# Moving one low part ahead of a normalisation's root on GpSimd, and two ScalarE steps by one relu, in a decoder layer

### What does this kernel compute?

```python
x = _layernorm(x + attention(x))
x = _layernorm(x + convolution_gate(x, ctx))
# the part that the change touches
gate = xt @ wg
top_val, top_idx = jax.lax.top_k(gate, 4)
gs = softmax(top_val); gs_eff = 1 + gs - stop_gradient(gs)
h = relu(einsum('nd,ehd->neh', xt, w1))
out_all = einsum('neh,eoh->neo', h, w2)
out = einsum('nk,nko->no', gs_eff, take_along_axis(out_all, top_idx))
x = _layernorm(x + out)
```

### What was edited?

Three moves in two engines' lists; no operation is added or removed.

- GpSimd: the Newton step and offset of the first pair (p = 0) stood behind the low part of tile 15 and `gates_apart(1)`. They now stand behind the low part of tile 16, the first of the third pair. Those of the second and third pairs stay behind tiles 23 and 28.
- ScalarE: the logarithm and the guess for the second pair stood ahead of relu 21, and stand ahead of relu 22.
- ScalarE: the final norm of the first pair stood behind relu 17, and stands behind relu 18. That of the second stays behind relu 25.

```diff
-ROOT_AT, GUESS_AT = 7, 5
+ROOT_AT, GUESS_AT = 7, 6
 LAST_ROOT_AT, LAST_GUESS_AT = 4, 4
@@ ScalarE
                 relu(k, k % E)
                 if k == 2 * E:
                     gate_exponent(1)
-                if k % E == 1 and k > E + 1:
+                if k in (2 * E + 2, 3 * E + 1):
                     final_norm(k // E - 2)
@@ GpSimd
                 split_hidden(k, k % E)
                 if k == E + 7:
                     gates_apart(1)
-                p = k // E
-                if k % E == (ROOT_AT if p < B // 2 - 1 else LAST_ROOT_AT):
+                p = (k - 1) // E if k <= 2 * E else k // E
+                if k == 2 * E or k > 2 * E and k % E == (ROOT_AT if p < B // 2 - 1 else LAST_ROOT_AT):
                     inverse_roots(B + 1 + p, ROOT_ONE * B + ROOT_MANY * p, 2)
                     final_offsets(p - 1)
```

### Where does the old version spend its time?

How to read it: one execution, slowest core, us unless ns; L and a number is a source line. 1 busy time by engine, 2 the same in 40 slices (tenths; PEclk the granted TensorE clock), 3 DMA queues, 4 the chain that set the end, 5 groups by cost and what they waited for, 6 DMA issues and landing times.

```text
span 191.1 us, 4279 instructions
## 1 busy us (share of the span) xinstructions
PE 179.2 (94%) x1296; PEld 137.1 (72%) x1296; DVE 152.4 (80%) x357; ACT 110.2 (58%) x442; POOL 123.9 (65%) x183
## 2 busy tenths in 40 slices
PE   7799999999999999899999999899999999899960
PEld 6566677777777777556666665457999999899950
DVE  0465758688888888995899999999799976996883
ACT  3278989998989897853242000045345783555530
POOL 2032454649494949698879999898554566747540
PEclk9999999999999999999999999999999999999997
DMA  4499930300000004211132332310000000101011
GB/s 128 150 266 373 403 120 5 116 26 2 0 2 3 0 5 115 106 35 52 54 95 90 91 109 87 107 58 0 0 3 0 0 5 2 57 3 48 7 55 55
DMA packets 10900, 13.53 MB, mean 71 GB/s; under 512 B 1536, under 2 KB 9856, under 8 KB 10496
## 3 DMA queue, kind: packets, MB, share of 16 engines
q1 hardware_dynamic: 10224, 13.02, 21.1%
q10 hardware_dynamic: 656, 0.27, 0.6%
HBM read 12.24 MB, written 1.05 MB: 70 GB/s over the span
## 4 chain that ended last, share of the span: by engine, by line
PE 67%; DVE 16%; issue 5%; ACT 3%; DMA 2%; POOL 2%; DVEq 2%; ACTq 0%; POOLq 0%
PE bank L1113 8%; PE bank L1305 8%; PE bank L1121 7%; PE bank L1307 7%; PE bank L1306 7%; DVE z L790 6%; PE bank L1076 6%; PE bank L1177 5%; DVE vT L799 5%; PE bank L1135 5%; PE bank L1156 3%; PE bank L1097 3%; DMA bqk_sb<-in_bqk 2%; ACT probs L289 2%; PE bank L1178 2%
## 5 line engine op out<-in xcount | busy, mean ns | idle before, releaser
L289 ACT ACTIVATE probs<-bank,bound 128x128 f32<-128x128 f32 x128 | 45.5, 383 | 4.7 <-DVE bound L733 4.2
L1177 PE MATMUL bank<-kv,toep_sb 128*128 128x512 f32 x64 | 33.1, 598 | 0.9 <-DVE z L790 0.9
L504 POOL TENSOR_TENSOR kv<-vT,ctx_c 128x512 f32<-128x512 f32 (+1 forms) x32 | 33.5, 1079 | 0.0
L618 POOL TENSOR_TENSOR hT_lo<-probs,hT_hi 128x256 fp32r<-128x256 f32 x32 | 23.4, 741 | 13.8 <-PE bank L1307 7.3
L733 DVE TENSOR_REDUCE bound<-bank 128x4 f32<-128x512 f32 x32 | 20.6, 686 | 12.8 <-PE bank L1113 12.8
L458 POOL TENSOR_TENSOR kM<-kT,const_sb 128x512 f32<-128x512 f32 x15 | 15.8, 1054 | 22.5 <-ACT kT L270 14.9
L289 ACT ACTIVATION_READ_ACCUMULATOR probs<-bank,bound 128x1 f32 x128 | 28.4, 222 | 0.0
L980 DVE SCALAR_TENSOR_TENSOR x_sb<-bank,weight,x_sb 128x256 f32<-128x256 f32 x58 | 24.5, 475 | 4.2 <-PE bank L1307 4.2
L1178 PEld LDWEIGHTS bank<-kv,toep_sb 128*128 128x128 f32 x64 | 12.2, 190 | 15.3 <-issue 15.3
L790 DVE TENSOR_TENSOR z<-bank,ctx_c 128x512 f32<-128x512 f32 x32 | 21.2, 683 | 1.3 <-PE bank L1178 0.3
L410 ACT ACTIVATE probs<-bank 128x256 f32<-128x256 f32 x32 | 12.2, 381 | 16.7 <-PE bank L1307 16.6
(11 more groups left out here) (126 smaller groups left out, 416.3 us busy)
## 6 DMA issues: line engine op xcount, KB each, us to landing
toep_sb<-in_toep SPq DMA_DIRECT2D x32, 128.0 KB, 2.0
ffn_sb<-in_ffnT SPq DMA_DIRECT2D x2, 1024.0 KB, 8.9
xT_sb<-in_xT SPq DMA_DIRECT2D x8, 128.0 KB, 6.5
x_sb<-in_x SPq DMA_DIRECT2D x1, 1024.0 KB, 9.2
ctx_r<-in_ctx_rows SPq DMA_DIRECT2D x1, 1024.0 KB, 11.8
ctx_c<-in_ctx_cols SPq DMA_DIRECT2D x1, 1024.0 KB, 11.6
out<-x SPq DMA_DIRECT2D x7, 128.0 KB, 1.7
w_sb<-in_WT SPq DMA_DIRECT2D x2, 256.0 KB, 4.1
```

What stands on the lines that cost most here:

```text
L289: ins = nc.scalar.activation(probs[:, c, t, r * S:(r + 1) * S], ps_heads[c][t][:, r * S:(r + 1) * S], ACT.Exp, bias=bound[:, c, t, r:r + 1 ...
L504: nc.gpsimd.tensor_tensor(kv[:, slot].rearrange("p (m j i) -> p m j i", i=CH, j=CH), at(vT).unsqueeze(2).to_broadcast(shape), at(ctx_c).un ...
L1177: mm(ps_conv[slot][:], near, kv[:, slot], start=True, stop=False)
```

### What were the times without the change?

| | before |
|---|---|
| median of three runs | 192.79 us (192.57 to 194.32) |
| profiled execution, its own time | 193.14 us |
| span of its trace | 191.1 us |
| mean granted TensorE clock | 0.993 of full speed |
| TensorE (PE) busy | 179.2 us, 94% of the span |
| VectorE (DVE) busy | 152.4 us, 80% |
| GpSimd (POOL) busy | 123.9 us, 65% |
| ScalarE (ACT) busy | 110.2 us, 58% |
| shares of the chain that ended last | PE 67%, DVE 16%, issue 5%, ACT 3%, POOL 2% |

### What happened to the run time?

The edit hardly moved the run time (-0.46%).

| | before | after |
|---|---|---|
| median, 20 runs of each | 193.07 us (192.43 to 194.32) | 192.17 us (191.91 to 193.73) |
| ratio after to before | | 0.9954, 95% interval 0.9939 to 0.9968 |
| profiled execution, its own time | 193.14 us | 191.91 us |
| span of its trace | 191.1 us | 189.8 us |
| TensorE busy | 179.2 us, 94% | 179.7 us, 95% |

A forecast was written before the change was run, and what follows sets the result against it. TensorE was taken to set the end, its one clear stop ahead of expert 16; expert 17 comes 0.78 us earlier, less some 0.1 for a slow first product, net 0.7: 192.79 - 0.7 = 192.1 us, range 191.5 to 192.8.

The forecast's parts named there:

- the prediction's first step: TensorE ahead of expert 16: low part 16 runs before root and offset, so expert 16 starts 0.89 us earlier, without a stop.
- That the gain lasts to the end: From expert 17 to the tail: the order stays the old one, so the 0.7 us gain should reach the end.
- the way to a slower end: GpSimd ahead of low part 17: root and offset twice as long put expert 17 1.1 us later than before, 193.9 us.
- what is given back at expert 17: TensorE at expert 17: wanted at 164.33, it starts at about 164.56 behind low part 17, 0.78 us earlier than before.
- The slow first product: TensorE behind the stop at expert 17: a first product of 0.39 against 0.28 us costs some 0.1 us.
- protective part: ScalarE: norm behind relu 18 keeps hidden 20 from being held; logarithm one relu later keeps relu 21 from being held; unpriced.
- the variance to come as late as before: Second pair's variance on ScalarE: ends at 168.47, hanging on VectorE's gate work rather than TensorE, and would hold up relu 21.

### Why was the prediction right, and which term was too large?

The time fell from 193.07 to 192.17 us, a ratio of 0.9954 [0.9939, 0.9968]; forecast was a fall of 0.7 us, from 192.79 to 192.1. That the level came out within 0.1 us is in part luck: the kernel before took 193.07 us over 20 runs and not the 192.79 of the first three, and the fall was 0.9 us and not 0.7, and the two misses cancel. The interval of the ratio allows a fall of 0.6 to 1.2 us; what tells 0.7 from 0.86 us below is the traces, one of each kernel.

**The cause.** In the kernel before, TensorE stood still for 0.73 us ahead of expert 16, the first of the third pair, because GpSimd computed the first pair's inverse root and offset, 1.91 us of 128x2 operations, before the low part of hidden tile 16, whose inputs had been ready since 160.08. The change does the low part first. Expert 16 now follows hidden 18 by 0.70 us instead of 1.59 (162.23 to 163.82). This was the prediction's first step, and it held: with GpSimd's list left as it was and only ScalarE's steps moved, the stop stayed at 0.72 us and the time was 1.0003 [0.998, 1.0026] of that before.

**That the gain lasts to the end.** Also held. From the first product of hidden 17 to the last norm the trace took 27.33 us before and 26.47 after, 0.86 us less, and behind the change TensorE's passes follow at 0.70 us in both, so that from hidden 21 to the last norm both take 20.71 us. With GpSimd's block ahead of low part 17 made 1.54 us longer, expert 17 started 1.56 us later and the kernel took 1.0055 [1.0028, 1.0081] of the time before; its trace from hidden 17 on was 0.83 us longer than that of the kernel before. So the way to a slower end that the prediction named (a block twice as long, 1.91 us more, for 1.1 us above before) is real, but the block that was moved did not grow: it became shorter.

**The mis-sized term: what is given back at expert 17.** The prediction had the low part of tile 17, now behind root and offset, hold expert 17 for 0.23 us; it held it for 0.05 (due at 163.94, started at 163.99). Expert 17 came 0.96 us earlier by its distance from hidden 18 (165.34 - 162.23 = 3.11 us before, 163.99 - 161.84 = 2.15 after), not 0.78. Of the 0.18, root and offset account for 0.16: from the start of the first operation to the start of the low part behind them they took 1.95 us before (161.09 to 163.04) and 1.79 after (161.40 to 163.19). The prediction's 1.91 is the same stretch, counted from the end of the row ahead of it, with which the first operation overlaps by 0.04 us. Another 0.04 is that the root starts 0.70 us behind low part 16 and not its recorded 0.74; expert 17 then starts 0.80 us behind low part 17 and not 0.78. The slow first product behind expert 17's short stop cost the 0.1 us that was forecast (0.81 against 0.70 from expert 17 to hidden 20).

The time of the block before was itself a stretched figure. GpSimd's timeline before, the first operation of the root and two later ones:

```profile
161.09 0.19 POOL L477 TENSOR_TENSOR nw_a<-rstd 128x2 f32<-128x2 f32 x1
...
161.91 0.44 POOL L483 TENSOR_TENSOR rstd<-rstd,nw_a 128x2 f32<-128x2 f32 x1
162.43 0.38 POOL L634 TENSOR_TENSOR final_offset<-moments,rstd 128x2 f32<-128x2 f32 x1
```

and VectorE's timeline before at the same time:

```profile
161.89 0.41 DVE L939 SCALAR_TENSOR_TENSOR ties<-apart,const_sb 128x256 f32<-128x256 f32 x1
162.33 0.42 DVE L943 SCALAR_TENSOR_TENSOR above<-apart,ties 128x256 f32<-128x256 f32 x1
```

Two of the six small operations, 0.19 to 0.20 us otherwise, end 0.05 to 0.06 us behind the end of a VectorE operation with two SBUF inputs (161.89 + 0.41 = 162.30 against 162.35; 162.75 against 162.81). After the change the block starts 0.70 us later against these two VectorE operations, which run at 161.50 and 161.94; it meets them with its second and third operation, nearer their ends (0.29 and 0.38 us instead of 0.44 and 0.38, again ending 0.05 and 0.06 us behind them), and the whole is shorter. The second pair's root and offset are the same six operations, and meet no such VectorE operation: in the trace before all six take 0.20 us and the block 1.53 (172.57 to 174.10), while VectorE only adds the experts' results, with one 128x256 input in PSUM and one in SBUF. The Trainium skill, page "SBUF — State Buffer", section "Who interferes with whom", says that VectorE with two SBUF inputs and a GpSimd instruction that reads SBUF contend for one port pair under an exclusive lock; these rows agree, with ends 0.05 to 0.06 us behind the holder's. No run took the VectorE operations away from this block, so that the lock causes the stretch is read from the overlap and from the second pair's block, and not tested.

**The ScalarE moves.** The prediction gave both a protective part and a price to neither. For the norm that held, and it was large: with the norm back behind relu 17 and all else as after, the trace lost 0.44 us of the 0.86 (26.91 us), because the norm waited 1.27 us for the later offset with relu 18 behind it, so that hidden 20 started late. The Trainium skill, page "PSUM — Partial Sum Buffer", section "Engine vs sequencer instructions", calls the queues of ScalarE, VectorE and GpSimd strict FIFO; the relu that sat behind a waiting norm is what that looks like here, for 1.27 us. With both ScalarE moves taken back the loss was 0.40 us (26.87 us). For the logarithm it failed as far as TensorE goes: with the norm behind relu 17, putting the logarithm back as well changed the trace by 0.04 us, and from hidden 21 on by 0.02. Ahead of relu 21 the logarithm did wait 1.49 us for the variance, but hidden 23, which needs relu 21, still started in step. The prediction took a delayed relu for a delayed TensorE, without looking at the slack of two tiles between them. It also took the variance to come as late as before, since it hangs on VectorE's gate work; but that work became shorter with the change (below), and the variance ended 0.5 us sooner, the offset taken off (168.44 before):

```profile
167.34 0.17 DVE L682 TENSOR_SCALAR nw_h<-moments 128x2 f32<-128x2 f32 x1
```

The kernel after with the logarithm alone put back was not run. As an estimate from the traces, logarithm, guess and relu 21 take 1.0 us together (168.67 to 169.66 with GpSimd's move alone), so relu 21 would have ended near 168.5, and hidden 23 started at 169.00 in the kernel after: by this estimate nothing would have been lost there either.

### What carries over to other kernels?

When an engine off the bottleneck runs a list in program order, put the piece that feeds the bottleneck next ahead of side work, and look for what else in that list, or in another engine's, now waits for the delayed side work: here half of the 0.86 us came only because the consumer of the later offset was moved behind the next relu too. Price each such wait by the slack of the thing it holds up: one relu was worth 0.4 us, another nothing. A duration taken from a row for work that moves in time is a duration beside its old neighbours: the same six operations took 1.95 us at their old place, 1.79 at the new one, and 1.53 a pair later.

### What did the runs show of the hardware that was not expected?

The stretching goes both ways: VectorE's operations, too, took longer beside GpSimd's. VectorE's timeline before, two 128x32 operations of the gate's weights (a comparison with one input and a constant, and a product of two SBUF tiles):

```profile
163.91 0.59 DVE L952 TENSOR_SCALAR chosen<-rank 128x32 f32<-128x32 f32 x1
...
165.06 0.55 DVE L965 TENSOR_TENSOR soft<-soft,total 128x32 f32<-128x32 f32 x1
```

and GpSimd's low parts at the same time:

```profile
163.04 1.42 POOL L618 TENSOR_TENSOR hT_lo<-probs,hT_hi 128x256 fp32r<-128x256 f32 x2
164.83 0.74 POOL L618 TENSOR_TENSOR hT_lo<-probs,hT_hi 128x256 fp32r<-128x256 f32 x1 [0.36 <-PE bank L1307]
```

Each of the two ends 0.04 us behind the end of a low part (164.50 against 164.46, 165.61 against 165.57). In the kernel after, where the low parts lay otherwise, they took 0.45 and 0.19 us; the comparison took 0.18 us with the lengthened block, where only 128x2 operations ran beside it. TensorE waited for none of these. That the two engines hold each other up is read from the overlap; no run tested it.
